# First product of a two-product graph layer in 32-row tiles, added over four banks

## The diff under test

From block 3 on (`ROWS = 3`) the first product too is cut into tiles of 32 rows: for each tile of `multiply`, row group g sums into bank 4 + g, eight matmuls where there were two. VectorE adds the four banks with one reduction into `y_sum`, which the transpose then reads. Since all of banks 4 to 7 are used, the first product of a block waits until the sums of the block before have been read. Each half of a product is split in two: 4 slots, 2 loads, 4 slots, 3 loads. The loads of blocks 5 and later wait for other points. `y_sum` shares its memory with the vectors of the start, so GpSimd's doubling of x comes one block sooner.

```diff
--- before.py
+++ after.py
@@ -43,9 +45,10 @@
     AT = [0, 3 * W // 8] + [0] * (NB - 2)
     COLUMN = [sum(WIDTH[:b]) for b in range(NB)]
     R = 4
+    ROWS = 3
     LAST, PREV = NB - 1, NB - 2
     FREE = FIRST[PREV] + SA[PREV]
-    LATE = [(PREV, 8, 12), (LAST, 0, 8), (PREV, 12, 16), (LAST, 8, 16)]
+    LATE = [(PREV, 8, 13), (LAST, 0, 8), (PREV, 13, 16), (LAST, 8, 16)]
     NORM = [(0, 8), (8, 12), (20, 8), (28, 12)]
     OWN = 8
     NU = n_users // P
@@ -67,13 +70,15 @@
         e_all = sb("e_all", [P, NT * D])
         y_rep = [sb(f"y_rep{i}", [P, W // Q * D]) for i in range(2)]
         y_own = sb("y_own", [P, W // 2])
-        vec_sb = sb("vec_sb", [P, 2 * D + 4])
+        y_sum = sb("y_sum", [P, W // 2])
         row_scale = sb("row_scale", [P, NT])
         stat = sb("stat", [P, 64])
         gc2 = sb("gc2", [P, P])
         ones2 = sb("ones2", [P, 2])
         gamma_col = sb("gamma_col", [P, 1])
 
+
+        vec_sb = y_sum[:, 0:2 * D + 4]
         beta_sb = vec_sb[:, D:2 * D]
         par = vec_sb[:, 2 * D:2 * D + 4]
         par_prod = stat[:, 0:2]
@@ -126,6 +131,10 @@
 
         def y_ps(b):
             return bank[4] if b % 2 == 0 else bank[6]
+
+        def y_part(g):
+
+            return bank[4 + g][:, 0:W // 2]
 
         def h_ps(b, chunk):
 
@@ -170,6 +179,7 @@
         x2_ready = sem("x2_ready")
         a_used = sem("a_used")
         y_done = sem("y_done")
+        y_summed = sem("y_summed")
         y_turned = sem("y_turned")
         y_ready_a = sem("y_ready_a")
         y_ready_v = sem("y_ready_v")
@@ -306,14 +316,16 @@
                         sp.wait_ge(t_ready, FIRST[b - 2] + (SA[b - 2] if SUP * (s + 1) <= PA else 2 * SA[b - 2]))
                     if b >= 5:
 
-                        if s in (1, 2, 3):
-                            sp.wait_ge(a_used, NS * (b - 5) + 2 * s + 4)
-                        elif s == 4:
-                            sp.wait_ge(t_used, FIRST[b - 2] + 11)
-                        elif s in (6, 7, 8):
+                        if s in (1, 3, 4):
+                            sp.wait_ge(t_used, FIRST[b - 2] + (0, 6, 0, 9, 11)[s])
+                        elif s == 2:
+                            sp.wait_ge(a_used, NS * (b - 5) + 9)
+                        elif s == 6:
+                            sp.wait_ge(t_used, FIRST[b - 2] + 14)
+                        elif s in (7, 8):
                             sp.wait_ge(a_used, NS * (b - 4) + 2 * s - 11)
                         elif s == 9:
-                            sp.wait_ge(t_used, FIRST[b - 1] + 3)
+                            sp.wait_ge(t_used, FIRST[b - 1] + 2)
                     sp.dma_start(panels(b)[:, SUP * s:SUP * (s + 1)],
                                  adj_rows[s, :, :, COLUMN[b]:COLUMN[b] + WIDTH[b]]).then_inc(
                                      a_in[HALF[b]][s] if b else a_first[s], 16)
@@ -362,7 +374,7 @@
                 add_sums(b, 0)
                 if b < PREV:
                     add_sums(b, 1)
-                if b == 2:
+                if b == 1:
                     double_x()
                 if 4 <= b < 4 + NBATCH:
                     center_c(b - 4)
@@ -551,7 +563,7 @@
                         landed(dve, b, s)
                 if n >= FREE + 16:
 
-                    dve.wait_ge(t_ready, FREE + 12)
+                    dve.wait_ge(t_ready, FREE + 13)
                 elif n >= FREE + 12:
                     dve.wait_ge(t_used, n - 12 + 1)
                 elif n >= FREE + 8:
@@ -572,7 +584,18 @@
                     dve.wait_ge(y_ready_a, 2 * b)
                     if b <= 3:
                         dve.wait_ge(y_ready_v, 2 * b)
-                nc.vector.transpose(y_own[:, 0:WIDTH[b] // 2], y_ps(b)[:, 0:WIDTH[b] // 2]).then_inc(y_turned, 1)
+                if b < ROWS:
+                    nc.vector.transpose(y_own[:, 0:WIDTH[b] // 2], y_ps(b)[:, 0:WIDTH[b] // 2]).then_inc(y_turned, 1)
+                else:
+                    if b > ROWS:
+                        dve.wait_ge(y_turned, b)
+                    else:
+
+                        dve.wait_ge(x2_ready, NBATCH)
+                    parts = psum[:, 4 * 512:8 * 512].rearrange("p (g c) -> p c g", g=4)[:, 0:W // 2]
+                    nc.vector.tensor_reduce(y_sum[:, :], parts, AXIS.X, ALU.add).then_inc(y_summed, 1)
+                    dve.wait_ge(y_summed, b - ROWS + 1)
+                    nc.vector.transpose(y_own[:, :], y_sum[:, :]).then_inc(y_turned, 1)
                 if b < 3:
                     dve.wait_ge(y_turned, b + 1)
                     if b == 2:
@@ -724,14 +747,20 @@
                 landed(pe, b, s)
                 if b == 0:
                     pe.wait_ge(e_ready, (SUP * s) // BATCH + 1)
-                if b >= 2 and s == 0:
+                cols = WIDTH[b] // 2
+                if s == 0 and b > ROWS:
+
+                    pe.wait_ge(y_summed, b - ROWS)
+                elif s == 0 and b == ROWS:
+                    pe.wait_ge(y_turned, b)
+                elif s == 0 and b >= 2:
 
                     pe.wait_ge(y_turned, b - 1)
-                cols = WIDTH[b] // 2
                 for t in range(SUP * s, SUP * (s + 1)):
-                    for c in range(2):
-                        mm = pe.matmul(y_ps(b)[D * c:D * (c + 1), 0:cols], e_all[:, t * D:(t + 1) * D],
-                                       panels(b)[:, t, cols * c:cols * (c + 1)], start=(t == 0), stop=(t == NT - 1))
+                    for rows, to in [(slice(0, P), y_ps(b))] if b < ROWS else [(slice(Q * g, Q * (g + 1)), y_part(g)) for g in range(4)]:
+                        for c in range(2):
+                            mm = pe.matmul(to[D * c:D * (c + 1), 0:cols], e_all[rows, t * D:(t + 1) * D],
+                                           panels(b)[rows, t, cols * c:cols * (c + 1)], start=(t == 0), stop=(t == NT - 1))
                     if b >= 4 and t == SUP * s:
 
                         mm.then_inc(a_used, 1)
@@ -856,15 +885,19 @@
             product(2, 12, 16)
             behind(4, 0, 1, 2, 3, 4)
             for b in range(3, LAST):
-                product(b, 0, 8)
-                behind(b + 1, 5, 6, 7, 8, 9)
+                product(b, 0, 4)
+                behind(b + 1, 5, 6)
+                product(b, 4, 8)
+                behind(b + 1, 7, 8, 9)
                 if b < PREV:
-                    product(b, 8, 16)
-                    behind(b + 2, 0, 1, 2, 3, 4)
-
-            product(PREV, 8, 12)
+                    product(b, 8, 12)
+                    behind(b + 2, 0, 1)
+                    product(b, 12, 16)
+                    behind(b + 2, 2, 3, 4)
+
+            product(PREV, 8, 13)
             product(LAST, 0, 8)
-            product(PREV, 12, 16)
+            product(PREV, 13, 16)
             product(LAST, 8, 10)
             turn_h(0)
             sum_squares(0)
```

## The computation

```python
u = par_u[0] * par_u[1] * (diag_u[:, None] * x[:2048] @ W_u) + x[:2048]
i = par_i[0] * par_i[1] * (diag_i[:, None] * x[2048:] @ W_i) + x[2048:]
e = concatenate([u, i], axis=0)
h = adj @ (adj.T @ e)
mu = mean(h, axis=-1);  var = var(h, axis=-1)
out = (h - mu) * rsqrt(var + 1e-5) * ln_gamma + ln_beta + x
result = layernorm(x + out, axis=-1)      # eps 1e-5
```

## Where the time went without the edit

| | before |
|---|---|
| time, median of 3 runs | 396.32 us (395.57 to 396.94) |
| the profiled execution | 395.91 us, span 394.1 us |
| granted TensorE clock, mean | 0.993 of full speed |
| TensorE (PE) busy | 380.8 us, 97% |
| TensorE weight loads (PEld) busy | 253.9 us, 64% |
| VectorE (DVE) busy | 270.0 us, 69% |
| ScalarE (ACT) busy | 103.2 us, 26% |
| GpSimd (POOL) busy | 86.6 us, 22% |
| loads of the matrix (queue q1) | 107.52 MB, 79.2% of 16 DMA engines' span |

### One profiled run, no edit

The page is one execution under the profiler, slowest core; times in us unless marked ns, Lnnn a source line. Parts: engine busy times, 40 slices in busy tenths (PEclk is TensorE's granted clock), DMA queues, the critical chain, the costliest instruction groups (busy, mean ns, idle before and its releaser), DMA issues.

```text
span 394.1 us, 15178 instructions
## 1 busy us (share of the span) xinstructions
PE 380.8 (97%) x7046; PEld 253.9 (64%) x7046; DVE 270.0 (69%) x277; ACT 103.2 (26%) x255; POOL 86.6 (22%) x100
## 2 busy tenths in 40 slices
PE   8989999999999999999999999999999999999990
PEld 8868766656666666666666666666666666666770
DVE  5997634765629394765849394855749493999864
ACT  2122210401431350161026014301611350152232
POOL 2300030303079130304031330403041130302022
PEclk9999999999999999999999999999999999999997
DMA  7999999999994988989798988989798988300021
GB/s 233 331 362 367 386 386 385 386 386 387 384 384 153 333 280 271 326 288 331 245 342 275 311 272 288 325 274 320 265 325 276 345 268 286 106 3 3 3 68 67
DMA packets 61300, 108.63 MB, mean 276 GB/s; under 512 B 2219, under 2 KB 15148, under 8 KB 61238
## 3 DMA queue, kind: packets, MB, share of 16 engines
q1 hardware_dynamic: 60928, 107.52, 79.2%
q10 hardware_dynamic: 310, 0.15, 0.1%
HBM read 106.35 MB, written 1.31 MB: 273 GB/s over the span
## 4 chain that ended last, share of the span: by engine, by line
PE 81%; SPq 7%; DVE 5%; DMA 3%; ACT 1%; issue 1%; POOLq 0%; POOL 0%; DVEq 0%
PE psum L778 41%; PE psum L733 38%; SPq L317 6%; DMA ring<-in_adj_dram 3%; DVE ring L565 3%; PE psum L795 1%; DVE turned L565 1%; PE psum L803 1%; ACT y_rep L408 1%; SPq L287 1%; POOLq L55 0%; POOL x_all L374 0%; DVE x_all L638 0%; DVE turned L632 0%; DVE h_sums L673 0%
## 5 line engine op out<-in xcount | busy, mean ns | idle before, releaser
L565 DVE STREAM_TRANSPOSE turned<-ring 128x1280 f32<-128x1280 f32 x140 | 198.4, 1478 | 66.4 <-PE psum L778 65.9
L733 PE MATMUL psum<-ring,e_all 128*64 128x256 f32 (+2 forms) x1760 | 179.0, 361 | 0.7 <-DMA ring<-in_adj_dram 0.6
L778 PE MATMUL psum<-turned,y_rep 32*64 32x320 f32 x4480 | 159.1, 430 | 1.3 <-ACT y_rep L408 1.0
L733 PEld LDWEIGHTS psum<-ring,e_all 128*64 128x64 f32 x1760 | 118.9, 137 | 61.6 <-issue 11.4
L778 PEld LDWEIGHTS psum<-turned,y_rep 32*64 32x64 f32 x4480 | 98.7, 132 | 57.2 <-issue 8.8
L357 POOL TENSOR_TENSOR h_sums<-h_new,h_sums 128x320 f32<-128x320 f32 x72 | 60.4, 872 | 270.6 <-ACT h_new L421 270.6
L408 ACT COPY y_rep<-y_own 32x256 f32<-32x256 f32 (+2 forms) x152 | 59.4, 391 | 91.7 <-DVE y_own L575 89.9
L421 ACT COPY h_new<-psum 128x320 f32<-128x320 f32 x72 | 28.9, 428 | 156.4 <-PE psum L778 137.4
L575 DVE STREAM_TRANSPOSE y_own<-psum 128x256 f32<-128x256 f32 (+2 forms) x11 | 4.6, 418 | 42.5 <-PE psum L733 42.5
L565 DVE STREAM_TRANSPOSE ring<-ring 128x1280 f32<-128x1280 f32 x20 | 28.1, 1473 | 0.1
L778 PE MATMUL psum<-ring,y_rep 32*64 32x320 f32 x640 | 22.8, 430 | 0.1
(11 more groups left out here) (56 smaller groups left out, 78.5 us busy)
## 6 DMA issues: line engine op xcount, KB each, us to landing
ring<-in_adj_dram SPq DMA_DIRECT2D x90, 1024.0 KB, 6.5
ring<-in_adj_dram SPq DMA_DIRECT2D x10, 640.0 KB, 10.3
ring<-in_adj_dram SPq DMA_DIRECT2D x10, 384.0 KB, 7.2
x_all<-in_x_dram SPq DMA_DIRECT2D x5, 256.0 KB, 4.9
out_dram<-x_all SPq DMA_DIRECT2D x2, 384.0 KB, 2.5
out_dram<-x_all SPq DMA_DIRECT2D x2, 256.0 KB, 2.1
ring<-in_constants_dram ACTq DMA_DIRECT2D x1, 96.0 KB, 3.2
ring<-in_weights_dram ACTq DMA_DIRECT2D x1, 32.0 KB, 3.0
```

Of the source, the lines that this page charges most:

```text
L565: nc.vector.transpose(slot(n).rearrange("p (m t i) -> p t m i", i=Q, m=GA), of.rearrange("p t (m j) -> p t m j", j=Q)).then_inc(t_ready, 1)
L733: mm = pe.matmul(y_ps(b)[D * c:D * (c + 1), 0:cols], e_all[:, t * D:(t + 1) * D], panels(b)[:, t, cols * c:cols * (c + 1)], start=(t == 0) ...
L778: mm = pe.matmul(h_ps(b, chunk)[g][D * h:D * (h + 1), 0:PW], y_rep[b % 2][rows, m * D:(m + 1) * D], by_half[rows, i, h], start=(m == 0 and ...
```

## Timing with the edit

The edit cost 19.6% of the run time.

The changed kernel takes 475.24 us (median, 471.59 to 479.37) against 395.97 us for the kernel before on the same chip, four runs each. The ratio is 1.1955, with a 95% interval of 1.1921 to 1.199: about 79 us slower, where 5 us faster was forecast. The run of 479.37 us was in a slower state of the chip and is left out of the ratio.

What follows compares the result with a forecast made beforehand. The prediction took TensorE to bound the kernel, through its time for one alternation of the two products. Its sum was 396.3 - 6.3 + 1.5 = 391.5 us; it predicted 391.3 us, between 386 and 402.

Steps and rivals of the forecast that it cites:

- the forecast gain (6.3 us): From the fourth block on, 18 pairs of stretches no longer lose 0.35 us each where 128-row and 32-row tiles meet.
- TensorE bounds the kernel: Where the change acts, TensorE is busy for 97% of the span, VectorE for 69%; TensorE's time per alternation counts.
- The loss at the meetings: Between stretches of the two products: a fixed 0.35 us a pair, taken for the pipeline draining where tile sizes meet.
- keeps the pace of 27 ns in 32-row tiles: First product: needs a 256-column matmul in 27 ns; expected nearly to hold, as the second sustains 320 columns in 33 ns.
- The feared 29 ns: First product: issuing or loading 64 columns needs 29 ns a pair, adding 0.7 us to each of 16 half blocks.
- VectorE's eight sums: Sums over four banks, estimated at 1.2 us each, hidden behind 4 or 5 slots of product before the banks' next use.
- Doubling the alternations costs nothing: With both products in 32-row tiles, twice as many alternations cost nothing and give VectorE its slots sooner.
- Added: 7,680 more matmuls and as many more weight loads: TensorE's added instructions from cutting the first product into 32-row tiles; the columns streamed at a time stay the same.
- Twice the instructions bring 1 to 2 us more: Some 32-row stretches already run 0.2 to 0.5 us long with nothing awaited; more instructions should add 1 to 2 us.
- The strongest way to the other side: First product: TensorE cannot keep 27 ns, costing 11 us and giving 402 us; slower overall had chance 0.24.

## Afterwards

### Why the prediction was wrong

**The main cause.** The changed kernel runs out of instructions. TensorE reads them in packets of 256 (16 KB) that come over the DMA engines on which the matrix is loaded. With the first product in 32-row tiles TensorE uses 256 instructions (128 matmuls and their weight loads) in 3.3 to 4.4 us where the full clock is granted. Beside the loads TensorE can often start the next 256 only 4.4 to 6.6 us after it started these, and 0.7 to 3.1 us pass from the start of the last instruction of such a packet to the start of the next. In the trace of the changed kernel 44 pauses of over 0.5 us add up to 84.8 us, every one before an instruction whose number is 193 modulo 256 in TensorE's stream, and every one ended 1.2 to 1.6 us after a packet of the instruction queue. The kernel before has two pauses of that length, 1.2 us, one of them at such a place. The runs show it from both sides: the changed kernel with a quarter of each load, and all of its instructions, took 392.4 us, while the same cut of the loads took only 2.8 us from the kernel before (393.9 us); the kernel before with each first-product matmul cut into four of 64 columns, so without a 32-row tile there but with the same number of instructions, took 474.9 us and paused at the same places of the stream. With the first product in 64-row tiles, so with half of the added instructions and the full loads, the kernel took 403.6 us. With the new order and load points and 128-row tiles it took 398.1 us, and with the old order and load points and 32-row tiles 475.5 us.

**How the sum closes.** The span grew by 79.6 us, the pauses by 83.6 us. The remaining -4 us has the sign of the forecast gain (6.3 us), less what took time besides: the granted clock fell to 0.5 (1.2 GHz) in four short stretches of the changed kernel (13.6 us together), the first at the end of a pause of 2.4 us, and in the kernel before not once before its tail; and the first changed stretch starts 0.9 us later (72.47 us against 71.58). How much of those four stretches was hidden behind the supply wasn't taken apart, so this last step is argued and not shown.

Point by point:

- *TensorE bounds the kernel, so what counts is its time for one alternation.* Right, but "TensorE's time" was taken as the time of its matmuls. It is also the time in which its instructions come, and for that the share of busy time says nothing.
- *Where 128-row and 32-row tiles meet, 0.35 us a pair of stretches is lost, and the change removes 18 of them, 6.3 us.* The loss at the meetings is gone with them. In the changed kernel with a quarter of each load, half a block of the matrix (8 slots of the second product and 20 tiles of the first) with two pairs of stretches takes 17.24 us (start of a second-product stretch at 255.86 us, of the next but one at 273.10 us), against 17.58 us before with one pair, and 17.92 us with two pairs and 128-row tiles. In the times of whole kernels it is partly seen: with light loads in both, the changed kernel is 1.5 us faster, with 3.9 us more of pauses. The Trainium skill, in "TensorEngine Tiling (Array Packing)", section "Key Properties", has a change of the tiling mode drain TensorE; by that statement the rows agree, with 0.34 us for one more pair.
- *A first-product matmul of 256 columns keeps the pace of 27 ns in 32-row tiles.* Right. In the changed kernel with light loads 121 of them run from 260.07 to 263.35 us, 27.1 ns each. The feared 29 ns did not come there; it came with 128-row tiles of 64 columns (3.73 us for 128 matmuls).
- *VectorE's eight sums take about 1.2 us each and are hidden.* Right: 1,224 ns each, and TensorE never waits for VectorE there.
- *Doubling the alternations costs nothing.* Right as far as it goes: with the order alone and 128-row tiles the kernel took 398.1 us, 1.7 us more.
- *Added: 7,680 more matmuls and as many more weight loads.* A slip by a factor of two. The profile has 3,840 more matmuls and 3,840 more weight loads, 7,680 instructions in all (10,886 against 7,046 of each).
- *Twice the instructions bring 1 to 2 us more of the short unexplained idle times.* **This is the step that failed.** They came to 67 us of idle time put down to "issue"; from start to start its 44 long pauses are 84.8 us. The trace of the kernel before had the sign: 32-row stretches that were 0.2 to 0.5 us longer with nothing awaited, and one with a pause of 0.68 us before an instruction at 193 modulo 256. The prediction scaled those idle times with the number of instructions, as if each block cost a little. They were the edge of a limit. Between 107 and 343 us the kernel before has 35 blocks of 256 instructions. The 13 that are all in 32-row tiles take 4.3 us as a rule; four take longer (4.5 to 5.2 us), and the longest ends in that pause of 0.68 us. The other 22 reach into 128-row tiles, take 4.7 to 10.8 us, and none ends in a pause of over 0.3 us: the next packet comes in that time. With every block at 3.3 to 4.4 us against a supply of up to 6.6 us, blocks beside loads pay the difference again and again.
- *The strongest way to the other side: TensorE can't issue at 27 ns, 402 us.* The direction was right, and the mechanism and the size were wrong. The pace inside a stretch held; the supply between the stretches failed, and it cost 80 us and not 11. The range ended at 402 us, since no price above 11 us was thought of. (The terms add up to 391.5 us and the forecast was 391.3 us; no term stands for the 0.2 us.)

The Trainium skill, in "Runtime: NRT & Kernel Launch", section "Instruction fetch mechanics", describes the refill in 16 KiB blocks of 256 instructions over a DMA queue of the sequencer; the packets of 16 KB and the pauses at every 256th instruction agree with it. It also calls the cost of crossing such a boundary "mostly hidden" because the issue is slower than the refill. By that the supply would have added next to nothing to the forecast 391.3 us. Here the measurement decides: the crossing is hidden when no load runs (blocks of 3.7 us without a pause), and not under full loads (up to 6.5 us a block, 3.1 us of it paused).

Left open: whether the packet waits in the queues of the DMA engines behind the loads' packets or in the memory behind them. The trace shows only that it starts 2.0 to 4.3 us after the block's start in the 44 blocks that end in a pause and 0.3 to 1.5 us without loads, and then takes 0.9 to 1.3 us in either case. Open too is why some blocks under full loads get their packet early (one at 145.23 us took 3.9 us) and others late.

### What to carry to other kernels

Before a matmul is cut into more and smaller ones, work out how long 256 instructions of TensorE last (here a float32 matmul of the program is two matmuls and two weight loads, four instructions) and compare it with the longest supply that a trace under the same loads shows; here some 5.5 us for 256 instructions were nearly free of pauses (403.6 us in 64-row tiles), and 3.8 us were not (475.2 us in 32-row tiles), beside loads of 1 MB. Idle times put down to "issue" that come at equal distances in the instruction stream, and a packet count of the instruction queue that grows with the change, are the sign. A short unexplained idle time in the densest stretch of a kernel isn't a small rate to be scaled up; it may be the edge of a limit that the rest of the kernel happens to respect.

### What the runs showed of the hardware

- The supply of TensorE's instructions is at most about one packet of 256 ahead here: each of the 44 pauses ended 1.2 to 1.6 us after the end of a packet of the instruction queue, and the next packet started 2.0 to 4.3 us after the start of the block in blocks that ended in a pause, 0.3 to 1.5 us in blocks without loads.
- 64-row tiles meet 32-row tiles at the same price as 128-row tiles do: half a block of the matrix took 17.94 us with the one and 17.92 us with the other.
- A 128-row matmul of 64 columns ran at 29 ns (128 of them in 3.73 us), where a 32-row matmul of 256 columns ran at 27 ns (121 of them in 3.28 us). Both do the first product in as many instructions, and the first way is a little slower.
- The kernel with the pauses also lost clock: four short stretches (13.6 us together) at a granted clock of 0.5 before its tail, and none in the kernel before. Most of the 44 pauses had no such stretch behind them, so that the pauses cause them isn't shown. The windows of the changed kernel right after a pause of 2.39 us and of the 3.2 us behind it (busy times, granted clock, DMA share, GB/s) show 56 matmuls against 95 in nearly the same time:

```profile
91.30:94.70 3.40, 3.40 (x56) 1.77 (x64) 1.55 (x2) 0.00 (x0) 0.00 (x0) 0.54 1.05 386
94.80:98.00 3.20, 2.72 (x95) 1.62 (x86) 3.20 (x3) 0.75 (x2) 0.68 (x1) 1.00 1.05 387
```
